# One joined transfer in place of three for the split queries and keys of layer 1's first part

## The chip, the cores and the metric

The kernel runs on the 8 cores of one Trainium2 chip. Each core computes one sample of the batch on its own, and nothing passes between cores. The time is the device time of the slowest core in microseconds (us), the median of several executions. The profile shows one execution, on the slowest of its cores (core 4). The engines are TensorE (PE, with its weight loads PEld), VectorE (DVE), ScalarE (ACT), GpSimd (POOL) and SyncE (SP), which issues nearly all DMA transfers.

## What is computed

A two-layer audio tower on an input of (8, 128, 750): a token step, then attention and a feed-forward step twice, each added to the running result.

```python
h = _L0_tok_ref(x, L0_tok_W, L0_tok_b)                    # two-way moving average over time, then 128 -> 256
h = h + _L0_attn_ref(_layernorm(h), ...)                  # causal attention, 16 heads of 16
h = h + _L0_ffn_ref(_layernorm(h), ...)                   # 8 experts, each token goes to the best one
h = h + _L1_attn_ref(_layernorm(h), ...)                  # causal attention with rotary q and k
h = h + _L1_ffn_ref(_layernorm(h), ...)                   # int8-quantised 256 x 256 matmul
```

In the attention of layer 1, `scores = einsum(q, k) / 4`, masked to the causal half, a softmax over the keys, and the weighted sum of the values.

## The kernel before

The 750 tokens of a core are 6 blocks of 125, in 3 parts of two blocks (p = 0, 1, 2: first, second and third part). Each part passes through the chain of steps of a layer. To keep float32 precision in bf16 matmuls, the queries and keys are split into three bf16 pieces each, high, mid and low. ScalarE makes the high piece (step `qk`, line 1089 by its helper), VectorE the rest (line 1390), ScalarE the mid piece (step `mid`, also 1089), VectorE the low piece (step `low`, line 1402), all in the tile `parts`. SyncE sends them to a DRAM scratch tensor `spread` (step `out`, function `part_out`, line 727) and reads them back as strips in the layout that the score matmuls want (step `strips`, line 738): 6 strips of 125 KB into the queries `qp` and 6 into the keys `kp`. `Q_PARTS` and `K_PARTS` say which of the three pieces each strip carries. `PIECES` (line 50) says for each part which of the pieces go out together: one transfer for each group, and the strips of a group wait for that group's transfer alone. Layer 0's first part takes another way (`pack`, on TensorE), so the first entry of `PIECES` is used in layer 1 only.

Softmax needs the maximum of each row ahead of the scores. That is a pass of its own in 8 rounds (`ROUNDS`, line 55): rounds 0 and 1 are the two halves of the heads of the first part, 2 and 3 of the second, 4 to 7 the four quarters of the third. Step `max` multiplies a piece of scores on TensorE (line 844) and reduces it on VectorE (lines 1419 and 1422). TensorE begins the first `max` of a part when all 12 strips have landed (`max_`, line 829). The last `max` of a round also splits the maxima into three bf16 pieces on VectorE (lines 1434 to 1447). Step `shift` turns these on TensorE (line 857), ScalarE copies them out and issues a small DMA (line 1135) that puts them into three more rows of `qp`; then come the `scores` (line 875), the exponentials on ScalarE (line 1144), the causal mask on GpSimd (line 1288) and `values` (line 893).

Behind the attention of a part follow `turn` (VectorE lines 1457 and 1459), `ao`, `wo` (VectorE line 1381), the statistics `stats` (1364, 1368), `apply` (ScalarE line 1096), `quant` (VectorE lines 1529 to 1541), `qt`, `ffn` (VectorE line 1548) and `store` (1555). The third part has steps of its own at the end, `wofirst`, `turnlast`, `wolast` and others (`LAST`).

The order of the steps on each engine is not written by hand. `program()` (line 344) plays a list scheduler once, when the kernel is built: `all_steps()` (line 218) gives the steps and what each needs, `WORK` (line 144) a cost for each on each engine, `MOVE` (line 177) and `ISSUE` a cost for transfers, which grows with the number of pieces or strips, and `FIRST` (line 181) priority offsets by the step's name. Each engine then runs its list in order and waits at semaphores. Whatever changes a need or a cost so moves every later step. VectorE and TensorE share a ring of three PSUM banks for the maxima, so TensorE can be at most three `max` steps ahead.

The change also reaches `part_out`, which then waits for all three pieces: the low one first, then the mid and the high.

```python
q0, q1 = PIECES[p][piece][0], PIECES[p][piece][-1] + 1
sp.wait_ge((s_high, s_mid, s_low)[q1 - 1][layer], made(layer, w, p))
```

Of the kernel before, what the change touches and what calls it, by code (L numbers as in the profile page):

```python
# [46 lines left out]
NSTRIP = len(Q_PARTS)  # L47


PIECES = (((0,), (1,), (2,)), ((0, 1, 2),), ((0, 1, 2),))  # L50
KROWS = NSTRIP * DH
SROWS = KROWS + 3

# [65 lines left out]
def strips_of(w, p, piece):  # L119
    return [i for i, q in enumerate((Q_PARTS, K_PARTS)[w]) if q in PIECES[p][piece]]  # L120

# [15 lines left out]
def max_work(layer, r, u):  # L137
# [38 lines left out]
CROWDED = 4.0  # L176
MOVE = {"out": lambda layer, w, p, piece: 0.65 * len(PIECES[p][piece]), "store": lambda p: 2.0, "storelast": lambda t: 1.0,
        "loads": lambda: 6.5, "loads2": lambda: 4.5,
# [39 lines left out]
def all_steps():  # L218
# [3 lines left out]
    def add(s, *needs):  # L222
        steps[s] = needs
# [6 lines left out]
    def queries_keys(layer, p, *needs):  # L230
# [5 lines left out]
        for w in range(2):  # L236
            for piece, made in enumerate(PIECES[p]):
                add(("out", layer, w, p, piece), (("qk", "mid", "low")[max(made)], layer, w, p))
# [24 lines left out]
    def attention(layer):  # L263
        for r, (p, h0, nh) in enumerate(ROUNDS):
            for u in range(len(UNITS[r])):
                made = [("pack", w, UNITS[r][u][1] // GH) for w in range(2)] if (layer, p) == (0, 0) else \
                    [("strips", layer, w, p, len(PIECES[p]) - 1) for w in range(2)]
                rr, last = layer * NR + r - 2, u == len(UNITS[r]) - 1
# [204 lines left out]
def tower(nc, x, first, b_tok_in, wqvk_in, causal_in, misc_in, wo0_in, w1_in, w2_in, wqkv_in, wo1_in, rhs_in, out):  # L473
    ctx = ExitStack()
    with ctx:
# [3 lines left out]
        def sem(name):  # L479
            return ctx.enter_context(nc.semaphore(name))  # L480
# [12 lines left out]
        def part_of_misc(name, pattern, **sizes):  # L493
# [109 lines left out]
        s_low = [sem(f"part_low{n}") for n in range(2)]  # L603
        s_spread = [[[[sem(f"spread{n}_{w}_{p}_{i}") for i in range(len(PIECES[p]))] for p in range(NP)] for w in range(2)]
                    for n in range(2)]
# [67 lines left out]
        def made(layer, w, p):  # L673

            return 2 * (p - (layer == 0)) + w + 1
# [24 lines left out]
        def _(sp):  # L700
# [19 lines left out]
            def part_out(s, layer, w, p, piece):  # L720

                q0, q1 = PIECES[p][piece][0], PIECES[p][piece][-1] + 1
                sp.wait_ge((s_high, s_mid, s_low)[q1 - 1][layer], made(layer, w, p))
# [979 lines left out]
```

## Time and profile before

| what | value |
|---|---|
| time before, median of 3 runs | 310.43 us (310.37 to 310.75) |
| time of the profiled execution | 310.44 us |
| span of its slowest core (core 4) | 308.7 us |
| spans of the 8 cores | 303.1 to 308.7 us |
| PE busy | 267.1 us (87%) |
| DVE busy | 220.5 us (71%) |
| ACT busy | 175.9 us (57%) |
| POOL busy | 63.3 us (21%) |

The profiled execution took 310.44 us, of which the span from the first to the last instruction of core 4 is 308.7 us. Busy shares are means over the whole span. A stage of the kernel can be bound by an engine whose mean is low, so the shares are read again for each stage below. PE's busy time is modelled, and a half clock makes it longer.

### The profile page before, as it was taken

The numbers are of one execution on the slowest core, as the hardware profiler recorded it, in microseconds if no ns is written. First come the engines' busy times: TensorE is split into PE (matmuls) and PEld (weight loads), VectorE is DVE, ScalarE is ACT, GpSimd is POOL, SyncE is SP. The second block draws the span as 40 slices with busy tenths as digits, with TensorE's granted clock in tenths as the row PEclk, the third lists the DMA queues.
The fourth block names the chain that finished last, engine by engine and source line by source line (L and its number), as shares of the span: only waits on it lengthen the run. The fifth ranks groups of instructions, "written<-read, shape, count | busy, mean of one in ns | idle before, by whom it ended". The sixth has DMA issues, their size and how long they took to land. (4 is left out here: it accounts for less than half of the span.)

```text
span 308.7 us, 6190 instructions; the slowest of 8 cores (303.1 to 308.7 us)
## 1 busy us (share of the span) xinstructions
PE 267.1 (87%) x2246; PEld 179.6 (58%) x2246; DVE 220.5 (71%) x675; ACT 175.9 (57%) x319; POOL 63.3 (21%) x125
## 2 busy tenths in 40 slices
PE   2879999689999999979998598799999999998832
PEld 1638875466656556667655386575655655684321
DVE  5657879638899897522475882667994989994475
ACT  8667554626466676693735444353763676755810
POOL 9350011121152110220101210051220230110320
PEclk9999999958999999997999999957999999999995
DMA  7001767960000000000005874000064000010011
GB/s 167 36 0 69 153 181 146 263 203 2 5 0 3 2 2 1 3 1 2 0 2 138 176 179 110 2 2 0 21 181 107 0 3 2 2 36 1 3 33 33
DMA packets 13740, 17.51 MB, mean 57 GB/s; under 512 B 2080, under 2 KB 11534, under 8 KB 13710
## 3 DMA queue, kind: packets, MB, share of 16 engines
q1 hardware_dynamic: 13188, 16.99, 21.5%
q8 instruction: 18, 0.29, 0.4%
q10 hardware_dynamic: 522, 0.12, 0.2%
q14 instruction: 12, 0.10, 0.1%
HBM read 12.38 MB, written 4.61 MB: 55 GB/s over the span
## 5 line engine op out<-in xcount | busy, mean ns | idle before, releaser
L1144 ACT ACTIVATE probs<-st 125x500 f32<-125x500 f32 x168 | 91.9, 586 | 57.2 <-PE st L875 51.5
L1419 DVE CUSTOM_DVE_ANT_0 bank<-bank,causal 125x500 f32<-125x500 f32 (+1 forms) x128 | 76.8, 627 | 8.0 <-PE bank L844 7.5
L844 PE MATMUL bank<-kp,qp 96*125 96x250 bf16 (+1 forms) x384 | 70.5, 280 | 1.6 <-DMA kp<-spread 0.5
L875 PE MATMUL st<-qp,kp 99*125 99x250 bf16 (+1 forms) x384 | 63.6, 274 | 5.9 <-ACT probs L1144 5.1
L1288 POOL TENSOR_SCALAR_AFFINE_SELECT probs<-probs 125x500 f32<-125x500 f32 x48 | 30.9, 648 | 178.7 <-ACT probs L1144 178.7
L844 PEld LDWEIGHTS bank<-kp,qp 96*125 96x125 bf16 x384 | 45.1, 144 | 23.4 <-issue 10.3
L893 PE MATMUL acc<-probs,va 125*17 125x250 f32 (+1 forms) x768 | 54.5, 365 | 2.3 <-ACT os L1089 1.5
L875 PEld LDWEIGHTS st<-qp,kp 99*125 99x125 bf16 x384 | 40.3, 143 | 20.7 <-ACT probs L1144 12.8
L1422 DVE TENSOR_REDUCE mx<-bank 125x1 f32<-125x250 f32 (+2 forms) x88 | 41.6, 484 | 7.3 <-PE bank L848 6.1
L1381 DVE TENSOR_TENSOR res<-bank,res 125x256 f32<-125x256 f32 x20 | 8.4, 422 | 28.6 <-PE bank L955 17.8
L893 PEld LDWEIGHTS acc<-probs,va 125*17 125x17 f32 x768 | 13.9, 97 | 19.3 <-issue 12.5
L1089 ACT ACTIVATE xt<-bank 128x500 f32<-128x500 f32 (+4 forms) x24 | 12.9, 538 | 20.6 <-PE bank L764 11.0
L1419 DVE DVE_READ_ACCUMULATOR2_ANT mx<- 125x1 f32 x128 | 18.1, 141 | 0.0
L1089 ACT ACTIVATE os<-acc 128x250 f32<-128x250 f32 x24 | 9.1, 381 | 9.9 <-PE acc L893 9.8
L954 PE MATMUL bank<-w,hidden 128*125 128x256 f32 x48 | 12.5, 406 | 1.0 <-ACT hidden L1167 1.0
L784 PE MATMUL bank<-w_first,hidden 128*125 128x256 f32 x24 | 7.5, 487 | 5.9 <-DVE hidden L1322 5.9
L1089 ACT ACTIVATE parts<-bank 128x500 bf16<-128x500 f32 x10 | 5.6, 584 | 11.3 <-PE bank L809 9.5
L943 PE MATMUL bank<-xt,w 128*128 128x250 f32 x48 | 11.9, 378 | 0.0
L1269 POOL TENSOR_SCALAR veps<-mv 125x2 f32<-125x2 f32 x14 | 3.2, 227 | 42.7 <-DVE mv L1368 42.4
L772 PE MATMUL bank<-w_o,xt 128*125 128x256 f32 x40 | 11.2, 405 | 0.0
L962 PE MATMUL bank<-w_qkv,xt 128*125 128x512 f32 x24 | 10.8, 594 | 0.0
L954 PEld LDWEIGHTS bank<-w,hidden 128*125 128x125 f32 x48 | 9.3, 204 | 2.6 <-issue 1.4
(174 smaller groups left out, 371.5 us busy)
## 6 DMA issues: line engine op xcount, KB each, us to landing
qp<-spread SPq DMA_DIRECT2D x30, 125.0 KB, 3.3
kp<-spread SPq DMA_DIRECT2D x30, 125.0 KB, 3.6
spread<-parts SPq DMA_DIRECT2D x8, 375.0 KB, 4.4
w<-in_w SPq DMA_DIRECT2D x2, 512.0 KB, 9.1
w_qvk<-in_wqvk SPq DMA_DIRECT2D x1, 768.0 KB, 7.2
w_qkv<-in_wqkv SPq DMA_DIRECT2D x1, 768.0 KB, 11.1
spread<-parts SPq DMA_DIRECT2D x6, 125.0 KB, 2.8
w_o<-in_wo SPq DMA_DIRECT2D x2, 256.0 KB, 9.0
```

Source lines behind the costliest of these rows:

```text
L772: last = mm(o[0:TB, 0:D], xt[:, c, t * TB:(t + 1) * TB], weights[:, c], start=(c == 0), stop=(c == KC - 1))
L844: last = mm(o[0:TB, j * n + k:j * n + k + w], qp[0:KROWS, p, h0 + j, i % BP * TB:(i % BP + 1) * TB], kp[layer][0:KROWS, (k0 + k) // TP, h0 ...
L875: last = mm(st[n % SBANKS][0:TB, j * nq:(j + 1) * nq], kp[layer][:, kb // BP, h, kb % BP * TB:(kb % BP + 1) * TB], qp[:, p, h, TP - nq:TP] ...
L893: last = mm(acc[32 * j:32 * j + DH + 1, a % ABANKS, TP - nq:TP], va[layer][:, kb, g * GH + j, :], probs[:, n % RING, j * nq:(j + 1) * nq], ...
L943: mm(to, w_1[:, k, m * 128:(m + 1) * 128], xt[:, k, tokens(p)], start=(k == 0), stop=False)
L954: mm(o[0:TB, 0:D], ghid[p % 2][:, m, j * TB:(j + 1) * TB], w_2[:, m, :], start=(m == 0), stop=False)
L962: last = mm(o[0:TB, :], xt[:, c, t * TB:(t + 1) * TB], w_qkv[:, c, 0:2 * D], start=(c == 0), stop=(c == KC - 1))
L1089: return nc.scalar.activation(o, i, ACT.Copy)
L1144: nc.scalar.activation(probs[:, chunk % RING, half * 500:(half + 1) * 500], st[n % SBANKS][0:TB, 0:500], ACT.Exp, scale=scale).then_inc(s_ ...
L1288: g.affine_select(out=o, in_=o, compare_op=ALU.is_ge, fill=0.0, base=0, pattern=[[0, GH], [1, TB]], channel_multiplier=-1).then_inc(s_mask ...
L1419: ins = v.tensor_tensor_reduce(o[0:TB, 0:n], o[0:TB, 0:n], causal[:, SPLIT * TB - n:SPLIT * TB], 1.0, NEG, ALU.add, ALU.max, to)
L1422: ins = v.tensor_reduce(to, o[0:TB, 0:nh * n].rearrange("p (h t) -> p h t", h=nh), AX.X, ALU.max)
```

## The change

One entry of `PIECES` is different: the first part's pieces go out together, as those of the other two parts do.

```diff
-PIECES = (((0,), (1,), (2,)), ((0, 1, 2),), ((0, 1, 2),))
+PIECES = (((0, 1, 2),), ((0, 1, 2),), ((0, 1, 2),))
```

SyncE has 8 steps fewer. The six transfers of 125 KB into `spread` become two of 375 KB, and the twelve strips, the same as before, are issued as six for the queries and then six for the keys. Since the scheduler reads `PIECES` through the needs and the costs, the order of TensorE, VectorE, ScalarE and GpSimd changes from the first maxima of layer 1 to the end. Nothing of the arithmetic changes. Three places show how.

On TensorE, around the first maxima of layer 1 (line 844; 848 adds the mask; 979 is the scale of the last weights, 764 with `xn` turns the third part's normalised rows, 772 makes its values, 922 the gate's logits). Before:

```order
L979 MATMUL bank<-w_qvk,ones 125x128 x2
L844 MATMUL bank<-kp,qp 125x125
L848 MATMUL bank<-maskb,identb 125x125
...
L764 MATMUL bank<-w_first,xn 128x125 x4
...
L772 MATMUL bank<-w_qkv,xt 125x256 x2
L922 MATMUL bank<-misc,xt 125x8 x4
```

and now:

```order
L979 MATMUL bank<-w_qvk,ones 125x128 x2
L764 MATMUL bank<-w_first,xn 128x125 x4
L772 MATMUL bank<-w_qkv,xt 125x256 x2
L922 MATMUL bank<-misc,xt 125x8 x4
L844 MATMUL bank<-kp,qp 125x125
L848 MATMUL bank<-maskb,identb 125x125
```

The turning, the values and the logits of the third part moved from behind the first four maxima to ahead of all of them.

On VectorE, at the end of round 2 (1419 on 125x500 are its last maxima, 1440 to 1447 split them, 1494 to 1504 rotate the third part's queries and keys, 1390 and 1402 make their pieces). Before:

```order
L1419 ISA bank,mx<-bank,causal 125x500
L1419 ISA mx 125x1
L1440 TENSOR_SCALAR ms<-mx 125x16
...
L1447 TENSOR_TENSOR ms<-mr,ms 125x16
L1494 TENSOR_TENSOR qr<-bank,misc 125x512
...
L1504 TENSOR_TENSOR qr<-qr,xn 125x512
L1419 ISA bank,mx<-bank,causal 125x375
```

and now:

```order
L1494 TENSOR_TENSOR qr<-bank,misc 125x512
...
L1504 TENSOR_TENSOR qr<-qr,xn 125x512
L1419 ISA bank,mx<-bank,causal 125x500
...
L1390 TENSOR_TENSOR rest<-bank,parts_1 128x500 x2
...
L1440 TENSOR_SCALAR ms<-mx 125x16
...
L1447 TENSOR_TENSOR ms<-mr,ms 125x16
L1402 TENSOR_TENSOR parts_1<-rest,parts_1 128x500 x2
```

The rotation moved ahead of the last four maxima of round 2, and these, with their splitting, behind it.

On VectorE, from round 7 to the last block (1434 and 1447 frame the splitting of the last maxima; 1381 with `res` adds an output projection, 1364 and 1368 are statistics, 1529 to 1541 the quantisation of the second part, 1548 and 1555 its last step, 1567 and 1569 belong to `turnlast`, 1574 to the last statistics). Before:

```order
L1434 TENSOR_TENSOR mx<-mx 125x8
...
L1447 TENSOR_TENSOR ms<-mr,ms 125x8
L1381 TENSOR_TENSOR res<-bank,res 125x256
L1364 BN_STATS stats<-res 125x6 x2
L1368 BN_AGGR mv<-stats 125x2 x2
L1529 TENSOR_REDUCE am<-xn 125x2
...
L1569 TENSOR_TENSOR xh<-bank,rden 125x128
L1548 SCALAR_TENSOR_TENSOR xh<-bank,am,w_qvk 125x256 x2
L1555 TENSOR_TENSOR res<-res,xh 125x512
L1381 TENSOR_TENSOR res<-bank,res 125x256 x2
L1574 BN_STATS stats<-res 125x6
```

and now:

```order
L1529 TENSOR_REDUCE am<-xn 125x2
...
L1434 TENSOR_TENSOR mx<-mx 125x8
...
L1457 RECIPROCAL rden<-bank 125x16
L1459 TENSOR_TENSOR xh<-bank,rden 125x2x128
L1548 SCALAR_TENSOR_TENSOR xh<-bank,am,w_qvk 125x256 x2
L1555 TENSOR_TENSOR res<-res,xh 125x512
L1381 TENSOR_TENSOR res<-bank,res 125x256 x2
L1567 RECIPROCAL rden<-bank 125x8
...
L1574 BN_STATS stats<-res 125x6
L1576 BN_AGGR mv<-stats 125x2
```

The second part's second projection, statistics and quantisation moved from behind the last maxima into rounds 6 and 7. Its last step moved from between `turnlast` and `wolast` to ahead of both. The first turn of the third part and its two `wofirst` additions moved the other way, from round 7 to behind it.

## Rows read from the trace of the kernel before

**Rows 1.** Spans and mean granted clock of cores 4 and 5.

```profile
core 4: 308.7 us, clock 0.948
core 5: 305.7 us, clock 0.958
```

**Rows 2.** Core 4, stretches: length; busy PE, PEld, DVE, ACT, POOL; PEclk, DMA share, GB/s.

```profile
212.00:232.60 20.60, 19.53 (x172) 11.71 (x170) 19.61 (x58) 12.87 (x27) 4.35 (x6) 1.00 0.30 86
237.50:279.80 42.30, 41.23 (x413) 26.91 (x412) 40.03 (x136) 27.64 (x56) 7.71 (x14) 1.00 0.03 8
```

**Rows 3.** Core 4, timeline of SP: start us, us, what; first and last strips.

```profile
165.86 1.86 SPq L738 DMA_DIRECT2D qp<-spread  x3
...
172.90 0.60 SPq L738 DMA_DIRECT2D kp<-spread  x1
```

**Rows 4.** Core 4, line 727 from 176 to 178 us, the second part's two joined transfers.

```profile
DMA to landing us min/median/max: 3.4/4.4/5.4
```

**Rows 5.** Core 4, line 738 from 172 to 174 us, the last three strips.

```profile
DMA to landing us min/median/max: 4.3/4.3/4.5
```

**Rows 6.** Core 4, timeline of VectorE and ScalarE: the low pieces, the third part's normalisation.

```profile
164.21 1.26 DVE L1402 TENSOR_TENSOR parts<-rest,parts 128x500 bf16<-128x500 f32 x2
176.47 1.09 ACT L1096 ACTIVATE xn<-res,offset,rstd 125x256 f32<-125x256 f32 x2 [0.22 <-POOL offset L1279]
```

**Rows 7.** Core 4, timeline of PE: first maxima; the steps now ahead of them.

```profile
177.20 0.27 PE L844 MATMUL bank<-kp,qp 96*125 96x125 bf16 x1 [0.50 <-DMA kp<-spread]
...
178.52 0.59 PE L764 MATMUL bank<-w_first,xn 125*128 125x125 f32 x4
...
180.20 0.94 PE L922 MATMUL bank<-misc,xt 128*125 128x8 f32 x8
```

**Rows 8.** Core 4, timeline around the first exponentials of layer 1.

```profile
197.86 1.28 ACT L1144 ACT_TABLE_LOAD   x1 [0.84 <-PE st L875]
...
199.80 0.97 PE L875 MATMUL st<-qp,kp 99*125 99x125 bf16 x6 [2.18 <-ACT probs L1144]
```

**Rows 9.** Core 4, timeline of VectorE: round 2's end, rotation, start of round 4.

```profile
211.41 0.69 DVE L1419 CUSTOM_DVE_ANT_0 bank<-bank,causal 125x500 f32<-125x500 f32 x1 [1.66 <-PE bank L844]
...
214.36 0.68 DVE L1494 TENSOR_TENSOR qr<-bank,misc 125x512 f32<-125x512 f32 x1
...
237.52 0.42 DVE L1381 TENSOR_TENSOR res<-bank,res 125x256 f32<-125x256 f32 x1 [3.25 <-PE bank L772]
```

**Rows 10.** Core 4, timeline of VectorE: the steps that cross the last maxima.

```profile
249.20 0.75 DVE L1364 BATCH_NORM_STATS2 stats<-res 125x6 f32<-125x256 f32 x2
249.99 0.25 DVE L1368 BATCH_NORM_AGGREGATE mv<-stats 125x2 f32<-125x6 f32 x2
...
259.07 0.68 DVE L1529 TENSOR_REDUCE am<-xn 125x2 f32<-125x512 f32 x1
...
261.64 0.55 DVE L1419 CUSTOM_DVE_ANT_0 bank<-bank,causal 125x375 f32<-125x375 f32 x1
...
269.31 0.26 DVE L1457 RECIPROCAL rden<-bank 125x16 f32<-125x16 f32 x1
...
269.94 0.41 DVE L1422 TENSOR_REDUCE mx<-bank 125x1 f32<-125x250 f32 x1
...
276.97 0.86 DVE L1381 TENSOR_TENSOR res<-bank,res 125x256 f32<-125x256 f32 x2
```

**Rows 11.** Core 4, timeline of the end: ScalarE, TensorE, VectorE.

```profile
289.18 1.09 ACT L1096 ACTIVATE xn<-res,offset,rstd 125x256 f32<-125x256 f32 x2
...
296.05 1.10 PE L1024 MATMUL bank<-w_o,xt 128*125 128x256 f32 x4 [0.55 <-DVE xh L1548]
...
296.75 0.86 DVE L1381 TENSOR_TENSOR res<-bank,res 125x256 f32<-125x256 f32 x2
```

**Rows 12.** Core 4, stretches ahead of the first maxima and behind the first exponentials.

```profile
170.00:177.20 7.20, 4.05 (x22) 2.78 (x20) 6.67 (x14) 3.00 (x6) 1.78 (x4) 1.00 0.82 170
...
196.80:212.00 15.20, 12.69 (x86) 9.31 (x86) 9.08 (x31) 8.92 (x16) 5.07 (x10) 0.66 0.01 2
```

**Rows 13.** Core 5, the second of these stretches.

```profile
196.80:212.00 15.20, 12.68 (x93) 8.32 (x91) 11.35 (x41) 9.00 (x17) 5.70 (x11) 0.89 0.01 2
```

## The prediction

> **What bounds the kernel now.** I read the views from the outside in: first the spans of the cores, then busy time by stages, then the timeline at the places where the order changes. The slowest core is core 4, with a lower mean clock than core 5, whose trace is otherwise much the same [rows 1]. The sum below is made against the profiled execution, 310.44 us (span 308.7 and 1.7 around it), which is the median of the runs shown, 310.43, to 0.01.
>
> From the first maxima of layer 1 no one engine has all the time. In rounds 2 and 3 VectorE is busy 19.61 of 20.60 us, and in rounds 4 to 7 it is busy 40.03 of 42.30, with TensorE at 41.23 beside it [rows 2]. The reader is to see that both are nearly full, and that what is added to VectorE there has at most 42.30 - 40.03 = 2.27 us of gaps to go into. Between these stages VectorE waits 3.25 us for TensorE, at the first projection of the first part [rows 9]. Behind the last maxima, VectorE has much time and ScalarE's exponentials set the pace; the last microseconds are a chain of small VectorE steps. So work that moves across the last maxima moves between a stage that is full on VectorE and one that isn't.
>
> **The transfers themselves.** Six transfers become two, and their issues on SyncE are fewer, which is worth nothing by itself: strips are issued one after another, from 165.86 to 172.90 + 0.60 = 173.50 [rows 3], and the last one is what the first maxima wait for (0.50 us of TensorE) [rows 7]. Now the first strip can't go when the high piece has landed. It needs the low piece, whose two halves end at about 164.9 for the queries and 165.47 for the keys [rows 6], and then the landing of the joined transfer, 3.4 to 5.4 us by the second part's [rows 4]. So strips begin at 168.3 to 170.3, 2.4 to 4.4 later than before. Twelve of them take the same 7.0 us from the first start to the last, and 4.3 to land [rows 5]: the last lands at 179.6 to 181.6, where TensorE went ahead at 177.20. The second part's transfers start behind these strips on SyncE, at 176 to 178, but its maxima come almost 20 us later, which covers it.
>
> **The first maxima: 0.** TensorE no longer stands at that wait, since the order puts three steps ahead of it. The third part's rows are ready at 176.47 + 1.09 = 177.56 [rows 6]. Turning them takes 0.59, the copy by ScalarE about as long, the values at most 1.1 (from 179.11, where the turn ends, to 180.20) and the logits 0.94 [rows 7]: 177.56 + 0.6 + 0.6 + 1.1 + 0.9 = 180.8. That falls inside 179.6 to 181.6, so the DMA wait is 0 to 0.8 and the late strips are covered by work that TensorE has to do anyway. If that cover were gone, the cost would be 2.4 to 4.4. VectorE likewise does the statistics and the gate before the maxima and not between them. I take 0. It can be below: ScalarE's table load for the exponentials stood behind `shift` and an idle 0.84 [rows 8], and that `shift` now comes later, so -0.8 is one end. The other end is +2.0, the difference between the two landings with nothing beside it.
>
> **Rounds 2 and 3: +2.0, of which 1.0 is absorbed.** The last maxima of round 2 and their splitting ran from 211.41 to 214.36, 2.95 us, while TensorE still made the third part's queries and keys, which the rotation at 214.36 needs [rows 9]. Now the rotation comes first, and this work lies behind it, with one more maximum (0.69, the first of the same row) and the first `turn` of the first part (0.63 by a like one [rows 10]): 2.95 + 0.69 + 0.63 = 4.3 more between the rotation and the end of round 3, in a stage that is full on VectorE. Against it, the rotation begins sooner, since four maxima less go ahead of it on TensorE. I take half of the 2.95 and the gap of 20.60 - 19.61 = 1.0 less: 4.3 - 1.5 - 1.0 = +1.8, with rounding +2.0. The third part's pieces are ready no later, so its strips aren't the next wait. Behind round 3 VectorE waited 3.25 for TensorE [rows 9], and TensorE now has one turn less to do there, so a later round 3 is partly absorbed. The ends are 0 and +2.0; I take +1.0.
>
> **Rounds 4 to 7: +2.7.** Into this stage come the second part's quantisation, 261.64 - 259.07 = 2.57 by the first part's, its statistics, 0.75 + 0.25, and one addition, half of 0.86. Out of it go a turn, 269.94 - 269.31 = 0.63, and two additions, 0.86 [rows 10]. 2.57 + 1.00 + 0.43 - 0.63 - 0.86 = +2.5 on an engine that is full. The lower end is what doesn't fit in the gaps, 2.5 - 2.27 = +0.2. The upper end adds a new wait: VectorE now has the first part's last step right behind round 4, while TensorE has it behind seven pieces of scores, and everything behind it on VectorE, the maxima of round 5 among them, is queued. Priced as the 1.66 for which VectorE waited for a bank [rows 9], that is +4.2. I take +2.7, near the row of the work itself, with a small part of the wait.
>
> **The end: -2.0.** ScalarE loses the two `apply` instructions, 1.09, from among the last exponentials: -1.0. The last projections waited 0.55 for the second part's last step on VectorE, which is now long done: -0.6. Of the two additions in a row of 0.86, one now comes behind the statistics of the block that is first: -0.4 [rows 11]. The `wofirst` steps that now stand between round 7 and the last scores take the place of the projection that stood there. The ends are -2.1 and, if TensorE paces the exponentials, only the 0.6.
>
> **Sum.** 0 + 1.0 + 2.7 - 2.0 = +1.7, so **312.1 us**. All low ends give -0.8 + 0 + 0.2 - 2.1 = -2.7, all high ends 2.0 + 2.0 + 4.2 - 0.6 = +7.6. Four separate terms don't go to one side together, so the forecast's own range goes about half way: 309.9 to 315.4.
>
> **Rivals.** *More half clock (slower still).* From 170 to 177 TensorE was busy 4.05 of 7.20 us, and the granted clock stayed at 1.00, the 2.4 GHz level [rows 12]. By the Trainium skill's page "TensorE: Matmul & The Clock Gate", section "Why this matters for your kernels", idle gaps between bursts of matmuls send the clock back to the lower level. This row speaks against it at this place so far. The new order takes the maxima out of 177 to 180.8 and leaves waits on ScalarE there, so TensorE would be idle for longer in one piece. The price comes from cores 4 and 5: in the 15.2 us behind the first exponentials, where TensorE had been idle 2.18 us [rows 8], core 4 was granted 0.66 and core 5 0.89 [rows 12, 13], and their spans differ by 3.0 us [rows 1]. One more such stretch costs 3.0: 315.1 us. It decides if the mean clock of 170 to 190 falls under about 0.8 on the slowest cores.
>
> *The gaps take it (faster).* VectorE's gaps of 2.27 in rounds 4 to 7 are waits for TensorE. If the moved quantisation runs while TensorE does scores, only 0.2 of the 2.5 is left and the end's -2.0 comes in full: 0 + 1.0 + 0.2 - 2.0 = -0.8, 309.6 us. For it speaks that TensorE can go three maxima ahead; against it, that its own time in that stage is just as full. It decides if VectorE's idle time there falls under 0.3 us.
>
> *Less half clock (faster).* The first exponentials come sooner, by up to 0.8, and TensorE's idle 2.18 shrinks. If every core then gets the short stretch of core 5, 3.0 go: 312.1 - 3.0 = 309.1 us. Against it: all eight would have to.
>
> *It nets out.* Later steps slide by less than the waits between them: 310.4 us.
>
> **Chances.** The forecast has 0.50, more half clock 0.18, the gaps 0.13, less half clock 0.12, netting out 0.07. About 0.2%, 0.6 us, is what a measurement of this kernel can tell from no change. Faster are the gaps and less half clock, 0.25. The same are netting out and the low edge of the forecast, 0.06 of it: 0.13. Slower is the rest, 0.44 + 0.18 = 0.62. The range for 8 times in 10 goes from the lower clock case to a little above the higher one, 309.0 to 315.6; it leaves out the far half of each.
>
> **What the new profile would show.** Strips that begin at 168 to 170 and the first maxima at 180 to 182, with at most 0.8 us of TensorE waiting for DMA, would show the first term right. Round 3 ending about 2 us later on VectorE, the splitting of round 7 about 3.7 later than 279.8, and from there to the end 2.0 less than before, would show the others. The forecast is wrong if the last maxima end where they did, if the clock has one stretch more or less on the slowest core, or if the first maxima wait on DMA for more than 2 us.

## The result, and the profile after

The changed kernel takes 321.21 us (median of 4 runs, 318.25 to 322.11), the kernel before on the same chip 310.59. The ratio is 1.0361, 95% interval 1.0328 to 1.0395: slower by 3.6%, where 312.1 us was forecast in a range of 309.0 to 315.6. Runs in which one half of the chip was over 1% slower than the other, or the time over 1.5% above the kernel's fastest, are left out of all ratios, this profiled execution (321.08 us) among them, so a ratio can differ from that of two medians. What is read below does not hang on that one execution: in the two behind the ratio, 321.34 and 322.11 us, the spans of the cores lie as far apart, 309.0 to 319.6 and 307.9 to 320.4 us.

The first view is that of the cores (span, mean granted clock), beside [rows 1]:

```profile
core 1: 319.3 us, clock 0.921
...
core 3: 307.4 us, clock 0.968
...
core 7: 319.3 us, clock 0.931
```

All cores run the same program, and they are 12 us apart. Core 3 is as short as a core of the kernel before; cores 7 and 1, the slowest, set the time, and I follow core 7. So I divide both by stages, at events that VectorE makes on every core: the end of the last low piece of layer 1's first part (line 1402), the ends of the splitting of rounds 1, 3 and 7 (line 1447), and VectorE's last instruction. Differences of these times, in us:

| stage | before, core 1 | before, core 4 | after, core 3 | after, core 7 |
|---|---|---|---|---|
| low piece to the end of round 1 | 30.3 | 30.8 | 32.6 | 32.6 |
| rounds 2 and 3 | 32.8 | 35.7 | 32.2 | 35.6 |
| rounds 4 to 7 | 48.9 | 48.9 | 51.9 | 56.2 |
| from there to the end | 25.4 | 25.5 | 25.0 | 25.0 |
| sum | 137.4 | 140.9 | 141.8 | 149.5 |

Between the slowest cores (4 before, 7 after) the sum grows by 8.6 us. The other 2 us of the 10.6 between their spans lie ahead of the end of the low piece, where the order is the same in both kernels: the low pieces end at 165.5 and 167.4, and from 162.8 to 167.6 over all cores of both.

Two things are to be read from the table. Core 3, which was granted the full clock (1.00, the 2.4 GHz level) in rounds 0 to 7, is 4.4 us longer than core 1 before. And core 7 has another 7.7 us in two stages. The stretches of core 3 (length; busy PE, PEld, DVE, ACT, POOL; PEclk, DMA share, GB/s), which answer to [rows 2]:

```profile
195.80:228.00 32.20, 28.80 (x258) 17.93 (x258) 28.25 (x89) 18.76 (x40) 8.69 (x15) 1.00 0.22 64
228.00:279.90 51.90, 47.20 (x478) 30.17 (x472) 43.58 (x153) 32.24 (x66) 9.58 (x19) 1.00 0.05 13
279.90:305.00 25.10, 15.43 (x117) 7.55 (x117) 11.73 (x36) 9.45 (x21) 3.03 (x6) 0.79 0.06 17
```

and of core 1 of the kernel before, rounds 4 to 7 and the end:

```profile
226.30:275.20 48.90, 47.09 (x479) 30.16 (x476) 42.15 (x146) 30.59 (x63) 7.70 (x14) 1.00 0.08 22
275.20:300.70 25.50, 15.56 (x129) 7.59 (x129) 14.01 (x44) 10.56 (x23) 4.16 (x10) 0.87 0.06 16
```

In rounds 4 to 7, TensorE does the same work (47.20 and 47.09 us), VectorE 43.58 - 42.15 = 1.4 more, and VectorE's idle time grows from 6.75 to 8.32: of the 3.0 us about half is moved work and half new waits. On core 7 the clock falls to the lower level (0.50, 1.2 GHz) in two of the same stages, each time at a gap of TensorE:

```profile
220.00:225.00 5.00, 2.95 (x19) 1.98 (x19) 4.96 (x17) 0.56 (x2) 0.00 (x0) 0.90 0.61 157
225.00:230.00 5.00, 4.95 (x28) 3.65 (x28) 3.15 (x10) 2.83 (x5) 1.07 (x2) 0.50 0.48 98
...
255.00:260.00 5.00, 3.11 (x26) 2.52 (x19) 3.15 (x11) 1.04 (x3) 0.00 (x0) 0.82 0.19 52
260.00:265.00 5.00, 5.00 (x30) 3.86 (x30) 3.52 (x10) 2.15 (x4) 0.64 (x1) 0.50 0.00 0
265.00:270.00 5.00, 5.00 (x34) 3.01 (x33) 3.21 (x13) 2.24 (x4) 0.64 (x1) 0.66 0.01 2
```

What TensorE waits for there is in its timeline (start us, us, instruction, idle before and its releaser). Line 857 is `shift`, 875 the scores of the second part (at 225) and the third (at 258):

```profile
220.06 0.21 PE L857 MATMUL bank<-identb,ms 125*48 125x125 bf16 x1 [0.23 <-DVE ms L1447]
...
221.68 1.96 PE L844 MATMUL bank<-kp,qp 96*125 96x250 bf16 x10 [0.33 <-DVE mx L1419]
225.04 1.09 PE L875 MATMUL st<-qp,kp 99*125 99x250 bf16 x4 [1.41 <-DMA qp<-mt]
...
258.57 1.09 PE L875 MATMUL st<-qp,kp 99*125 99x250 bf16 x4 [1.58 <-DMA qp<-mt]
```

Both times it is the small DMA that ScalarE issues behind `shift`. The maxima of round 2 and of round 4 are now late against the scores that are left of the part before, so TensorE reaches the next part's scores before their maxima are there. In the kernel before, no core waits over 0.2 us for this DMA in layer 1. The four matmuls of these rows take 1.09 us; on core 3, which waited as long at the third part, they take 0.65 and the clock stays at 1.00:

```profile
251.04 0.65 PE L875 MATMUL st<-qp,kp 99*125 99x250 bf16 x4 [1.68 <-DMA qp<-mt]
```

So the wait makes a half clock possible, not certain. All eight cores wait 1.58 to 1.74 us there, and two of them, 6 and 7, fall. The time is that of the slowest core: one core of eight is enough. Core 1, as long as core 7, has other stretches: its clock fell at 176.6 us, at 203.9 behind a wait of 1.17 us for the table load, and at 231.2 at the second part's scores, and its stages are 34.1, 38.8, 51.9 and 24.5 us.

The transfers and the first maxima, on core 3 (SP's timeline; the landing of the last eight strips; TensorE's timeline), answer to [rows 3, 5, 7]:

```profile
162.66 0.92 SPq L727 DMA_DIRECT2D spread<-parts  x2
165.18 3.82 SPq L738 DMA_DIRECT2D qp<-spread  x6
169.21 3.69 SPq L738 DMA_DIRECT2D kp<-spread  x6
```

```profile
DMA to landing us min/median/max: 2.9/3.0/3.0
```

```profile
175.73 0.62 PE L764 MATMUL bank<-w_first,xn 125*128 125x125 f32 x4 [1.27 <-ACT va L1089]
176.18 1.03 PE L772 MATMUL bank<-w_qkv,xt 128*125 128x256 f32 x4
177.05 1.01 PE L922 MATMUL bank<-misc,xt 128*125 128x8 f32 x8
177.91 0.25 PE L844 MATMUL bank<-kp,qp 96*125 96x125 bf16 x1
```

The last strip is issued at 172.3 and lands 3.0 later, at 175.3. The first maxima start at 177.91, not for a DMA but because the third part's turning, values and logits stand ahead of them, and the first of these waits for ScalarE. On six of the eight cores they start 14.7 us behind the low piece (cores 6 and 1, with a half clock there, 15.2 and 16.2), where the kernel before needs 11.1 to 12.4. Round 0 then takes 6.2 us and not 7.6, as that work is out of it. The net is 32.6 us to the end of round 1 on those six cores, for 30.3 to 31.6.

At the end, ScalarE has its `apply` less, as forecast (9.45 us of work in place of 10.56), but the half clock now begins ahead of the last output projection (line 1024), which takes 2.07 us on core 3 where it took 1.10 [rows 11]:

```profile
294.45 2.07 PE L1024 MATMUL bank<-w_o,xt 128*125 128x256 f32 x4
```

### The profile page after: what moved, and what is told of

Its sections match the earlier page's. It is cut to its first block and busy times, and to the rows that moved or that the text cites. A ratio compares the mean times of both kernels' runs of the same rounds, so it can differ in the third digit from the quotient of the medians.

```text
span 319.3 us, 6190 instructions; the slowest of 8 cores (307.4 to 319.3 us)
## 1 busy us (share of the span) xinstructions
PE 271.3 (85%) x2246; PEld 183.0 (57%) x2246; DVE 221.4 (69%) x675; ACT 176.7 (55%) x319; POOL 63.3 (20%) x125
## 5 line engine op out<-in xcount | busy, mean ns | idle before, releaser
L844 PE MATMUL bank<-kp,qp 96*125 96x250 bf16 (+1 forms) x384 | 72.0, 282 | 3.3 <-DVE mx L1419 1.2
L1288 POOL TENSOR_SCALAR_AFFINE_SELECT probs<-probs 125x500 f32<-125x500 f32 x48 | 30.8, 645 | 176.6 <-ACT probs L1144 176.5
L844 PEld LDWEIGHTS bank<-kp,qp 96*125 96x125 bf16 x384 | 45.8, 145 | 27.2 <-issue 12.9
L875 PEld LDWEIGHTS st<-qp,kp 99*125 99x125 bf16 x384 | 41.7, 146 | 23.2 <-ACT probs L1144 11.0
L1089 ACT ACTIVATE os<-acc 128x250 f32<-128x250 f32 x24 | 9.2, 381 | 10.3 <-PE acc L893 10.2
L784 PE MATMUL bank<-w_first,hidden 128*125 128x256 f32 x24 | 8.3, 528 | 6.5 <-DVE hidden L1322 6.5
L943 PE MATMUL bank<-xt,w 128*128 128x250 f32 x48 | 11.9, 377 | 0.0
L772 PE MATMUL bank<-w_o,xt 128*125 128x256 f32 x40 | 11.6, 414 | 0.0
L784 PEld LDWEIGHTS bank<-w_first,hidden 128*125 128x125 f32 x24 | 6.4, 274 | 8.0 <-issue 6.5
## 6 DMA issues: line engine op xcount, KB each, us to landing
w_qkv<-in_wqkv SPq DMA_DIRECT2D x1, 768.0 KB, 10.9
```

What stands on the lines that cost most here:

```text
L772: last = mm(o[0:TB, 0:D], xt[:, c, t * TB:(t + 1) * TB], weights[:, c], start=(c == 0), stop=(c == KC - 1))
L784: last = mm(o[0:TB, j * D:(j + 1) * D], way[:, t * TB:(t + 1) * TB], w_tok, start=(n == 0 and j == 0), stop=(n == 1), skip_group_check=True)
L844: last = mm(o[0:TB, j * n + k:j * n + k + w], qp[0:KROWS, p, h0 + j, i % BP * TB:(i % BP + 1) * TB], kp[layer][0:KROWS, (k0 + k) // TP, h0 ...
L875: last = mm(st[n % SBANKS][0:TB, j * nq:(j + 1) * nq], kp[layer][:, kb // BP, h, kb % BP * TB:(kb % BP + 1) * TB], qp[:, p, h, TP - nq:TP] ...
L943: mm(to, w_1[:, k, m * 128:(m + 1) * 128], xt[:, k, tokens(p)], start=(k == 0), stop=False)
L1089: return nc.scalar.activation(o, i, ACT.Copy)
```

## The experiments

My theory after this reading: the transfers cost little; the new order costs some 4 us on any core, and some 4 to 8 more where waits for the small DMA of `shift` bring the half clock. The rivals: the joined landing itself costs it, or the order's work alone does, whatever the clock. The kernels that add matmuls write them to columns of `acc` that nothing reads; nothing of the arithmetic is left out in any run. Line numbers in their traces are a few higher than in the kernel before. Ratios are to the kernel before on the same chip (312.3 to 312.8 us there).

| run | us, median | ratio to before | 95% interval |
|---|---|---|---|
| j_old | 316.41 | 1.0134 | 1.0075 to 1.0194 |
| s_new | 320.96 | 1.0274 | 1.0215 to 1.0333 |
| w_new | 316.44 | 1.0080 | 1.0030 to 1.0131 |
| w_old | 308.46 | 0.9874 | 0.9828 to 0.9920 |
| h_early | 313.67 | 1.0076 | 1.0032 to 1.0120 |
| h_late | 319.93 | 1.0291 | 1.0214 to 1.0368 |
| w_new2 | 316.85 | 1.0211 | 1.0162 to 1.0260 |
| j_oldw | 312.58 | 1.0020 | 0.9965 to 1.0076 |
| c_new | 320.19 | 1.0243 | 1.0167 to 1.0319 |
| w_new3 | 314.94 | 1.0084 | 1.0046 to 1.0123 |
| h_earlyw | 310.41 | 0.9965 | 0.9935 to 0.9995 |
| w_old2 | 310.92 | 0.9962 | 0.9917 to 1.0006 |

**Transfers and order apart: j_old and s_new.** Each takes one half of the change. In j_old:

```diff
-STEPS = all_steps()
-ORDER = program()
+PIECES = APART
+OTHERS = program()
+PIECES = JOINED
+STEPS = all_steps()
+ORDER = OTHERS | {"SP": program()["SP"]}
```

and in s_new the two names are exchanged.

> The joined transfers of the change, with the steps of TensorE, VectorE, ScalarE and GpSimd in the order of the kernel before; SyncE alone has the order of the change. If the new order costs the time and the transfers do not (my theory): 309.5 to 312, since the strips begin at about 165 us as they do in the changed kernel and the first maxima start within 2 us of 177.2. If the joined landing costs it: 316 to 322, with TensorE waiting for DMA at the first maxima.

> Three transfers each as before, with the other four engines in the order of the changed kernel. If the order costs the time (my theory): 318 to 322, with stretches of half clock on the slowest cores behind the starts of the second and third part's scores, and TensorE waiting there for the small DMA of shift. If the joined transfers cost it: 309.5 to 312.

s_new came out as expected: with the transfers of before, the order alone gives 320.96 us. Its low piece to the end of round 1 takes 32.6 to 32.7 us on every core and its first maxima start at +14.7 to +14.8, as in the changed kernel: the order sets this, not the transfers. The wait and the half clock are there too; on core 1:

```profile
223.06 0.65 PE L880 MATMUL st<-qp,kp 99*125 99x250 bf16 x4 [1.30 <-DMA qp<-mt]
```

```profile
225.00:235.00 10.00, 10.00 (x66) 6.01 (x65) 7.18 (x22) 4.51 (x9) 1.65 (x3) 0.50 0.67 154
```

j_old missed: 316.41, not 309.5 to 312. The transfers do cost something where nothing covers them. TensorE waits 0.69 to 3.53 us for the strips on the eight cores, the first maxima start 11.9 to 14.9 us behind the low piece (mean 13.7, before 11.6), and on four of the eight cores a half clock, which on core 4 begins ahead of that wait, stretches round 0 from 7.6 to 9.2 to 10.3 us. On core 4 (timeline of TensorE, then two stretches):

```profile
176.98 2.04 PE L777 MATMUL bank<-w_qkv,xt 128*125 128x256 f32 x4 [1.11 <-DVE rest L1395]
180.77 0.37 PE L849 MATMUL bank<-kp,qp 96*125 96x125 bf16 x1 [0.90 <-DMA kp<-spread]
```

```profile
170.00:178.00 8.00, 5.34 (x21) 3.13 (x20) 6.95 (x14) 2.19 (x4) 1.53 (x4) 0.90 0.59 143
178.00:190.00 12.00, 10.76 (x69) 9.50 (x67) 6.71 (x21) 3.21 (x9) 1.60 (x5) 0.64 0.67 195
```

Behind round 1 all of j_old's stages are those of the kernel before (rounds 4 to 7: 48.9 on all eight cores). So "the transfers cost little" falls for the old order: there they cost 1.3%. In the changed kernel the new order hides them behind a wait of its own: its stages up to round 1 are those of s_new, and the intervals of the two ratios just meet (up to 1.0333 and from 1.0328).

**The waits filled: w_new, and w_old for the kernel before.** The added lines of w_new, in `scores`, ahead of the wait for the small DMA:

```diff
+                    if (layer, p, g) in BUSY:
+                        for _ in range(BUSY[layer, p, g]):
+                            mm(acc[:, 0, 256:512], identb[:], pickb[:, 0:2, :].rearrange("p a n -> p (a n)"),
+                               start=False, stop=False, skip_group_check=True)
```

with `BUSY = {(1, 1, 0): 10, (1, 2, 0): 10}`. In w_old the same matmul, 20 times, stands ahead of the third `scores` step of layer 1.

> The changed kernel with 10 more matmuls (128x256, into columns that nothing reads) on TensorE ahead of its wait for the small DMA at the first scores of the second and of the third part in layer 1. If the idle TensorE at these two places brings the half clock, and the half clock the time (my theory): 309 to 314, and the half-clock stretches behind these places gone on most cores. If VectorE's work in the new order costs the time whatever the clock: 319 to 323. If the clock falls for other reasons: no fewer stretches and 319 to 323.

> The kernel before with 20 such matmuls on TensorE ahead of the third piece of scores of layer 1, where it stood idle for 2.18 us beside the table load. If that idle time brings the half clock that every core shows from 197 to 212: the stretch goes and the time is 306.5 to 309. If it does not: 310 to 312, with the granted clock of 196.8 to 212 still 0.66 to 0.89.

By the ratios, w_new gave back 2.8% of the 3.6%. The changed kernel was not run beside it; against s_new, which was (1.0274), it is 1.9%, with intervals that don't meet. The medians of all runs give a smaller gain, as in three of w_new's ten one core alone is long (319.2 to 320.3 us, its other seven cores 308.7 to 312.2): 316.44 is 1.2% above 312.76 of the kernel before. In the trace the half clock behind the two places is gone on all eight cores; on core 7:

```profile
220.00:235.00 15.00, 13.76 (x140) 8.87 (x140) 9.91 (x35) 8.91 (x18) 2.54 (x4) 1.00 0.55 124
255.00:270.00 15.00, 14.84 (x145) 9.34 (x143) 13.07 (x46) 10.56 (x23) 3.84 (x8) 1.00 0.01 2
```

Rounds 4 to 7 take 51.8 to 52.0 us on seven of the eight cores and 53.1 on core 3, which has a short stretch in round 4, behind another gap. The median, 316.44, is above my 309 to 314 because of a third place: four cores had a stretch in round 2, behind TensorE's wait of 1.17 us for the table load. On core 3:

```profile
195.00:200.00 5.00, 3.50 (x35) 1.97 (x33) 3.72 (x16) 3.89 (x8) 2.43 (x6) 0.88 0.00 0
200.00:210.00 10.00, 9.40 (x58) 6.71 (x51) 5.41 (x18) 5.05 (x10) 2.69 (x5) 0.55 0.01 3
```

w_old is the clearest of all. In the kernel before, TensorE stood idle for 2.18 us at this wait [rows 8] and the clock behind it was 0.66 to 0.89 [rows 12, 13]. With the fillers (line 873) nothing is left of it; core 3, timeline and stretch:

```profile
196.59 2.35 PE L873 MATMUL acc<-pickb,identb 128*128 128x256 bf16 x20
198.93 0.97 PE L879 MATMUL st<-qp,kp 99*125 99x125 bf16 x6
```

```profile
195.40:209.50 14.10, 13.63 (x115) 9.37 (x114) 11.22 (x43) 9.23 (x17) 5.70 (x11) 1.00 0.01 2
```

Rounds 2 and 3 take 32.1 us on all eight cores, where the kernel before has 32.8 to 36.2, and the time falls by 1.3%, to 308.46. It beats both kernels. The Trainium skill's page "TensorE: Matmul & The Clock Gate", section "Why this matters for your kernels", names idle gaps between bursts of matmuls, longer ones than this, as what sends the clock back; here the measurement decides: behind the gap of 2.18 us the clock was 0.66 to 0.89, and with the gap filled it is 1.00.

**A control: c_new.** The same 20 matmuls in the changed kernel where TensorE has work: `BUSY = {("max", 1, 3, 8): 10, ("max", 1, 6, 4): 10}`.

> A control: the changed kernel with 20 more matmuls of the same kind as those that filled its waits, but at two places where TensorE has work (10 in the middle of round 3, 10 in round 6). If it is the filling of the idle time that gave back 7 us (my theory): no gain here, 319 to 324 us, with the half-clock stretches of the changed kernel on several cores. If any change of the program at that size shifts the clock: 313 to 317 us as with the filled waits.

320.19 us, and no gain to be seen in the trace: the stages add up to 144.8 to 150.8 us over the cores (141.8 to 152.1 in the changed kernel), and the clock of all eight falls at some time between 223 and 258 us. The ratio, 1.0243, is below the 1.0361 of the changed kernel, in part because the kernel before took 312.44 us in these runs and not 310.59, so a small gain isn't excluded. (The 7 us of the expectation are too many: between the medians of the changed kernel and w_new lie 4.8.) Core 3, the slowest, still falls from 250 us on:

```profile
250.00:260.00 10.00, 8.08 (x66) 5.92 (x65) 7.26 (x22) 4.39 (x9) 1.11 (x2) 0.75 0.09 26
260.00:270.00 10.00, 10.00 (x65) 6.16 (x58) 5.59 (x20) 3.34 (x7) 0.64 (x1) 0.57 0.01 3
```

So the added work and the changed program alone don't do it; the closest pair for this is c_new and w_new3 below, run beside each other: 1.0243 with 20 matmuls elsewhere, 1.0084 with 40 in the gaps.

**One half of the order at a time: h_early and h_late.** Both have the joined transfers. `up_to` takes one order up to the time at which the planner begins the first maximum of round 4, and the steps that are left in the sequence of the other:

```diff
-ORDER = program()
+ORDER = up_to(("max", 1, 4, 0), NEW_ORDER, OLD_ORDER) | {"SP": NEW_ORDER[0]["SP"]}
```

and for h_late with the two orders exchanged.

> Joined transfers and the changed order up to the first maxima of round 4, the order of before behind them. If the moved steps themselves cost what the undisturbed cores of the changed kernel show (my theory): rounds 4 to 7 take 48.9 us between the splittings as before, not 51.9, and with the third part's late shift also gone no half clock there; 313 to 317 us. If what the first rounds leave behind sets rounds 4 to 7: still 51 to 52, and 318 to 321 us.

> Joined transfers and the order of before up to the first maxima of round 4, the changed order behind them. By my theory rounds 4 to 7 take 51.9 us or, with a half clock in them, up to 56, rounds 2 and 3 take 33 to 36 as before, and the time is that of the joined transfers in the old order plus 3 to 5: 318 to 321 us. By the rival, that the first rounds set the later ones: rounds 4 to 7 at 48.9 and 314 to 317 us.

Both came out for the theory. In h_early rounds 4 to 7 take 47.7 to 47.8 us on every core and the clock is at 1.00 in them; half clock is left in rounds 2 and 3 of six cores (32.2 to 37.0 us). In h_late they take 53.2 to 53.3 us on four cores, 1.3 more than I expected at full clock, and 54.6 to 57.2 on the rest. At full clock the changed order of these rounds so costs 4.2 us behind the changed first rounds (51.9 for 47.7) and 4.3 behind the old ones (53.2 for 48.9). What the first rounds leave behind doesn't set this, but moves rounds 4 to 7 by 1.2 to 1.3 us. On core 3 of h_early:

```profile
222.00:232.00 10.00, 7.81 (x54) 5.67 (x55) 6.43 (x21) 4.48 (x8) 1.27 (x2) 0.66 0.59 133
230.00:277.80 47.80, 46.03 (x470) 29.70 (x469) 41.23 (x143) 31.68 (x66) 8.34 (x15) 1.00 0.09 22
```

**More gaps filled: w_new2, then w_new3.** w_new2 adds 20 at the wait for the table load to w_new; w_new3 has 10 there, and 10 at one more place: `BUSY = {(1, 1, 0): 10, (1, 2, 0): 10, third: 10, ("max", 1, 4, 5): 10}`, where `third` stands for the third `scores` step of layer 1.

> The changed kernel with the 10 more matmuls at the first scores of the second and third part and 20 more ahead of the third piece of scores of layer 1's first part, where TensorE waits for the table load. If the half clock behind round 1 comes from that idle time (my theory): round 2 takes 19.8 us on nearly all cores, the spans lie within 2.5 us of each other at a clock of 0.96 to 0.973, and the time is 311 to 314.5 us, which leaves the 4.4 us that the order costs an undisturbed core. If not: 314 to 317 us as with the two places alone.

> The changed kernel with 10 more matmuls at each of four waits: the third piece of scores of the first part, the first scores of the second and third part, and the sixth maximum of round 4, where TensorE waits 1.1 us for VectorE and behind which the run with 20 at the first place had its stretch. If that wait brought that stretch (my theory): no half clock from 175 to 285 us on nearly all cores, rounds 2 and 3 at 33 to 34, rounds 4 to 7 at 52 to 53, 311 to 314 us. If the clock falls without a wait: a stretch elsewhere and 315 to 318 us.

w_new2 missed: 316.85 us. Round 2 was freed (20.6 to 20.7 us on all cores, 0.8 more than without half clock, so 20 were too many), but seven cores now fell in round 4 or 5, behind a gap of 1.1 us in round 4 that the changed kernel, w_new and c_new have too, where TensorE waits for the reduction of a maximum. On core 2 (timeline, then stretches):

```profile
239.17 0.38 PE L846 MATMUL bank<-kp,qp 96*125 96x250 bf16 x2 [1.07 <-DVE mx L1431]
```

```profile
235.00:240.00 5.00, 3.48 (x26) 2.92 (x27) 4.51 (x16) 1.21 (x3) 0.95 (x3) 1.00 0.00 0
240.00:250.00 10.00, 9.91 (x66) 5.56 (x64) 8.41 (x28) 5.03 (x11) 2.27 (x5) 0.54 0.00 0
```

w_new3 filled that one as well, and no core has a half clock from 175 to 285 us. Core 7, the same stretches:

```profile
235.00:240.00 5.00, 4.90 (x48) 3.41 (x50) 4.81 (x19) 3.84 (x8) 2.12 (x6) 1.00 0.00 0
240.00:250.00 10.00, 9.53 (x105) 5.74 (x105) 9.31 (x31) 5.96 (x13) 1.72 (x3) 1.00 0.05 12
```

All eight cores have the same stages to 0.2 us: 32.6, 33.1, 51.8 to 52.0, 24.5, in sum 142.1 to 142.2. This is the changed order without half clock up to there, 0.9 us of fillers in rounds 2 and 3 included: 1.0084 times the kernel before, whose slowest cores have theirs. The median, 314.94, is 0.9 above my upper end; the kernel before stood at 312.44 in these runs.

**Joined transfers made to pay: j_oldw and h_earlyw.** j_oldw is j_old with 20 fillers at the wait of the first maxima and 20 at the third piece of scores; h_earlyw is h_early with 10 at the third piece and 10 at the second part's first scores.

> Joined transfers in the order of before, with 20 more matmuls ahead of the wait of the first maxima for the strips and 20 ahead of the third piece of scores. If the joined transfers cost a later landing and through it a half clock (my theory): no half clock from 170 to 215, the first maxima still start 12 to 15 us behind the low pieces (11.1 to 12.4 before), and the time is 309 to 312 us. If the half clock there does not come from the idle time: 313 to 317 us as without the matmuls.

> The joined transfers, the changed order up to round 4 and that of before behind it, with 10 more matmuls at the third piece of scores of the first part and 10 at the first scores of the second. Without half clock the stages seen so far add up to 32.6 + 33.2 + 47.8 + 25.4 = 139.0 us behind the low pieces on every core, where the kernel before has 137.4 to 141.7: 307.5 to 310.5 us. If the fillers only move the half clock: 312 to 315 us as without them.

j_oldw: 1.0020, no difference from before that can be told, and 312.58 us is 0.6 above my range. Rounds 2 and 3 take 32.1 on all cores, but two cores still fell at 176 us, ahead of the fillers, and the later landing stays (first maxima at +13.2 to +16.3). h_earlyw came out as expected, 310.41: all cores at 138.9 to 139.8 in sum (33.1 to 33.2 and 47.7 to 47.8 in the middle), 0.35% faster than the kernel before (interval up to 0.9995), and with the joined transfers. w_old, without them, stays the fastest of all runs.

**Too much: w_old2.** w_old with 12 more ahead of the first maxima's wait.

> The kernel before with the 20 matmuls at the third piece of scores of layer 1 and 12 more ahead of the wait of its first maxima for the strips, where some cores stood idle for over 2 us and then had a half clock. If that wait brings those stretches: no half clock from 175 to 190 us, 306.5 to 308.5 us. If the 12 only delay the maxima where the strips are early: 308.5 to 310 us.

Neither came out: 310.92 us, ratio 0.9962, where w_old had 0.9874; the two intervals just overlap. No clock fell behind the wait for the strips, as on cores 4 and 5 of w_old, but on cores 0, 3 and 4 it had fallen before the fillers' place, so that the fillers ran at half speed too. Core 0:

```profile
176.97 2.04 PE L773 MATMUL bank<-w_qkv,xt 128*125 128x256 f32 x4 [1.11 <-DVE rest L1397]
```

From the low piece to the end of round 1 these three take 34.4 us, the four without a half clock there 31.4 to 31.7 (six cores of w_old: 30.3 to 31.6, cores 4 and 5: 36.5 and 34.7).

## Why the prediction was wrong

**The transfers: covered as forecast, and sooner.** The strips begin 2.0 us behind the low piece on core 3 (165.18 and 163.2) and up to 2.9 on the others, where before it was 0.4 (165.86 and 165.5): 1.6 to 2.5 later, and not 2.4 to 4.4. On no core does a DMA wait stand at the first maxima. They are as cheap as that only because the order puts other work there; without it (j_old) the first maxima start 2.1 us later, near the 2.4 that I gave as the price without cover, and a half clock comes on top.

**The first maxima, 0: wrong in the cover.** I had the chain right: 177.56 to 180.8 on core 4 is 15.3 behind its low piece, measured 14.7. But I set the whole of it down as work "that TensorE has to do anyway". Round 0 gave back 1.4 of some 3.1 us; the net is +1.8 to +2.3, the bound that I had on the other end.

**Rounds 2 and 3, +1.0: 0 to -0.6 at full clock.** 32.2 us on core 3; the kernel before has 32.1 without half clock (w_old) and 32.8 to 33.2 on the cores with a short one. The rotation begins 10.9 us behind the end of round 1 on core 3, in w_old 14.0: that it comes sooner pays for the splitting that comes later.

**Rounds 4 to 7, +2.7: +3.0.** The size was right, in part by luck. The make-up was 1.4 of work and 1.6 of waits, where I had 2.5 and 0.2, and by h_early and h_late the order of these rounds costs 4.2 to 4.3, of which the changed first rounds, which I had not counted here, give back 1.2 to 1.3. My 2.27 us of gaps were those of a window that begins at 237.50, inside round 4; over all of rounds 4 to 7 VectorE had 6.75 idle.

**The end, -2.0: -0.4.** The part of ScalarE came; the half clock over the last projection took about 1.0 of it back.

The terms so add to 141.8 - 137.4 = +4.4 where I had +1.7, with the short half clock of core 1 before still in the 137.4; core 1 of w_old, which has none there, takes 137.0. On core 4, on which I based the sum, the same comparison gives +0.9, because its rounds 2 and 3 were 2.9 us longer than core 1's, by half clock that core 3 after does not have. (The upper edge of the forecast's own range, half way from 312.1 to 318.0, is 315.1 and not 315.4.)

**The step that failed is the rival "more half clock".** It was the outcome, and I gave it 0.18. I put it at 170 to 190 us and priced it as one stretch of 3.0. There, two of the eight cores (6 and 1) did have one, but it made the way to the end of round 1 longer by only 0.4 and 1.5 us. What decided on core 7 came at the starts of the second and third part's scores: 35.6 - 32.2 = 3.4 and 56.2 - 51.9 = 4.3. On core 1, as long, it was the table load and the second part's scores, 38.8 - 32.2 = 6.6, beside those 1.5. I had read where the `max` steps, the rotation and the quantisation went, but not where `shift` and its small DMA then stand against the first scores that need them. And I took the clock as a property of one core, though the time is that of the slowest of eight, each with a chance of its own at every gap. w_new, w_new3 and c_new show the cause by filling and not filling the gaps: 1.0361 with the gaps left open, 1.0080 with two of them filled, 1.0084 with four, 1.0243 with such matmuls elsewhere. Without the half clock the change so costs 0.84%, some 2.6 us, beside a kernel before that keeps its own.

What stays open is which gap brings the half clock on which core. Of the waits of 1.58 to 1.74 us at the third part two of eight did, and the gap of 1.1 us in round 4 did so on seven cores of w_new2, on one of w_new and on none of the changed kernel. No view here tells them apart. Nor is the wait for the small DMA always there: four cores fell at the second part's scores, and only core 7 had waited over a microsecond. Cores 1 and 6 had waited 0.65 and 0.41 us, and core 0 not at all; in the 4 us before it fell, TensorE was never idle there for more than 0.33 us at a time:

```profile
219.50:223.20 3.70, 3.00 (x19) 1.64 (x18) 3.67 (x16) 0.53 (x2) 0.00 (x0) 1.00 0.59 217
223.20:226.70 3.50, 3.39 (x22) 2.53 (x22) 3.16 (x11) 2.29 (x5) 0.93 (x2) 0.52 0.57 142
```

The fillers of w_new took the half clock away at this place too, on every core. That the matmuls there keep the clock up is shown; that the one wait brings it down on each core is not.

## What to carry over

When a scheduler re-plans a kernel, look in the new order for the places where TensorE runs out of work ahead of a chain through other engines (maximum, split, turn, copy, small DMA, scores): a wait of 1 to 2 us there can cost 3 to 4 more behind it, and here it did on some of the eight cores. Divide the trace of every core at the same events before comparing kernels; what the work costs and what the clock costs then come apart. A few matmuls without use in such a gap can pay (w_old, 1.3%), but only in the gap, and no more of them than it holds.

## What was not expected of the hardware

- Without half clock, the stages of all eight cores agree to 0.2 us (w_new3). Of the 12 us between cores 3 and 7 of the changed kernel, 7.7 lie in two stages with half clock, and the other 4.2 ahead of the part that the change reaches (low pieces at 163.2 and 167.4).
- A gap of 1.17 us of TensorE was followed by a half clock on four of eight cores (w_new, round 2), one of 1.68 us on core 3 of the changed kernel was not.
- The small DMA of `shift` held TensorE back for 1.41 us on core 7 at the second part's scores; on core 3 of the same run the scores begin 3.6 us behind `shift` (215.79 to 219.37) without waiting for it, on core 7 5.0 (220.06 to 225.04).
